# Cross-attention in 16 stages of half the queries instead of 8, with the exponentials two half blocks behind the maxima

### Which function is being tuned?

```python
def reference(x, ctx, mask, ...):       # x 1024x128, ctx 6404x128, mask 1024x6404
    q = einsum('bsd,hwd->bhsw', layernorm(x), Wq) + bq     # 16 heads of 8
    k = einsum('btd,hwd->bhtw', ctx, Wk) + bk
    v = einsum('btd,hwd->bhtw', ctx, Wv) + bv
    logits = where(mask, -1e8, einsum('bhsw,bhtw->bhst', q, k))
    attn = einsum('bhst,bhtw->bhsw', softmax(logits), v) / sqrt(8)
    x = x + einsum('bhsw,ohw->bso', attn, Wo) + bo
    # then x + mixture of experts: one shared and 7 routed (top 2), 352 wide, on layernorm(x)
```

### Which lines change?

A stage is now a pair of heads and half of the queries: 16 stages (`NU`) of 5 half blocks, each with four exponentials and two reductions. `LAG` is still 2, but counts half blocks: the maxima run one stage and two half blocks ahead. The maxima of a stage are stored by one DMA instead of four, in another layout. In the usual case (5 blocks, none mixed) TensorE's program is unrolled with fixed addresses and reads keys and values where they lie; GpSimd only splits the maxima. The general case, in loops with copies, is kept as another branch and does not run here. The output bank is evacuated and cleared 16 times instead of 8, and a weighted-values step takes both key tiles of a half block. The third half block of a stage uses the banks in the order a, b, c, b; the others a, b, c, a. `prob` has three groups instead of two. `max_all` is half as large and, with other small buffers, lies in memory that is free at the time. The diff is cut to this; the lines removed from `block_step`, `attention` and `exps` stand in the listing above.

```diff
--- before.py
+++ after.py
     LAG = 2
-    MINB = LAG + 2
+    MINB = 4
+    NU = NS * QC
+    FIRST = MINB - LAG
+    EB = 2 * MINB
...
-    m_scr = nc.dram_tensor("m_scr", (NS, PARTS, 32, 4, 32), BF16, kind="Internal").ap()
+    m_scr = nc.dram_tensor("m_scr", (NU, 32, 4, PARTS, 32), BF16, kind="Internal").ap()
...
-        RING = (0, 1, 2, 0, 1, 2, 0, 1)
         OB = 3
         MB = 4
+
+        def ring():
+
+            order, table = [0, 1, 2], []
+            for u in range(NU):
+                stage = []
+                for n in range(MINB + 1):
+                    a, b, c = order
+                    if n == FIRST:
+                        stage.append(((a, b, c, b), (u * (MINB + 1) + n) % 3))
+                        order = [a, c, b]
+                    else:
+                        stage.append(((a, b, c, a), (u * (MINB + 1) + n) % 3))
+                        order = [b, c, a]
+                table.append(stage)
+            return table
+
+        RING = ring()
...
-            for s in range(NS):
-                sp.wait_ge(max_split, 4 * (s + 1))
-                for b in range(4):
-                    sp.dma_start(m_scr[s, :, :, b, :].rearrange("j c q -> c j q"), max_p[32 * b:32 * b + 32, :, :]) \
-                        .then_inc(max_stored, 16)
-                sp.wait_ge(max_stored, 64 * (s + 1))
+            for u in range(NU):
+                s, c = divmod(u, QC)
+                sp.wait_ge(max_split, 4 * (u + 1))
+                sp.dma_start(m_scr[u, :, :, :, :].rearrange("c b j q -> b c (j q)"),
+                             max_p[:, :, :].rearrange("p j q -> p (j q)")).then_inc(max_stored, 16)
+                sp.wait_ge(max_stored, 16 * (u + 1))
                 for h in range(2):
                     r0 = h * HALF + MAX_ROW
-                    sp.dma_start(q_st[r0:r0 + PARTS, s, :],
-                                 m_scr[s, :, QT * h:QT * h + QT, :, :].rearrange("j t b q -> j (t b q)")) \
+                    sp.dma_start(q_st[r0:r0 + PARTS, s, c * 512:(c + 1) * 512]
+                                 .rearrange("j (t q) -> j t q", q=32),
+                                 m_scr[u, 4 * h:4 * h + 4, :, :, :].rearrange("t b j q -> j (t b) q")) \
                         .then_inc(max_in, 16)
-                if s + 2 < NS:
+                if c == 0 and s + 2 < NS:
                     passed(k_rest_in, nblk * (32 * (s + 2)))
                     sp.wait_ge(k_tail_in, 32 * (s + 2))
                     if s >= 2:
-                        passed(k_copied[1], nblk * (s - 1) + LAG)
+                        passed(sc_ready, nblk * (8 * (s - 1)) + 4 * EB)
                     load_tail(s + 2)
                     load_rest(s + 2)
...
+            def usual_path():
+                for u in range(NU):
+                    split_max(u)
+
+            with pool.If(general > 0):
+                general_path()
             with pool.Else():
-                attention(False)
+                usual_path()
...
+            def exps(u, n, e, used):
+
+                banks, group = RING[u][n]
+                act.wait_ge(pv_done, used)
+                for k in range(4):
+                    act.wait_ge(sc_ready, e * 4 + (k + 1))
+                    nc.scalar.activation(prob[:, group, k, :], PS[:, banks[k], :], ACT.Exp).then_inc(exp_done, 1)
+
+            def evacuate(u):
+
+                act.wait_ge(pv_done, nblk * (u + 1) + EB)
+                nc.scalar.activation(o_sb[:, u, :], PS[:, OB, :], ACT.Copy).then_inc(o_evac, 1)
+
+            for u in range(NU):
+                for n in range(FIRST):
+                    e = act.snap(nblk * u + (EB + n))
+                    exps(u, n, e, nblk * u + (EB + n - 2))
+                    if n == 0 and u:
+                        evacuate(u - 1)
+                with act.Fori(MINB, nblk) as it:
+                    e = act.snap(it + nblk * u + (MINB + FIRST))
+                    exps(u, FIRST, e, act.snap(it + nblk * u + again(act, it) * 2 + (MINB + FIRST - 2)))
+                for i in range(LAG):
+                    e = act.snap(nblk * (u + 1) + (EB - LAG + i))
+                    exps(u, FIRST + 1 + i, e, nblk * (u + 1) + (EB - LAG + i - 2))
+            evacuate(NU - 1)
...
-            def scores(s, e, b, c, masked):
-
-                e8 = pe.snap(e * 8)
-                if c == 0:
-                    pe.wait_ge(k_copied[b], e + 1)
-                    if masked:
-                        pe.wait_ge(mask_exp[b], e + 2)
+            def scores(u, n, it, e, b, masked):
+
+                s, c = divmod(u, QC)
+                banks = RING[u][n][0]
+                at = keys_of(it) + b * KT if isinstance(it, int) else 0
+                if not isinstance(it, int):
+                    pe.wait_ge(k_copied, nblk * u + it + (1 + MINB * (NU - 1 - u)))
+                if masked and b == 0:
+                    pe.wait_ge(mask_exp, e * 2 + 2)
                 for h in range(2):
-                    u = 4 * b + 2 * c + h
-                    if u >= 3:
-                        pe.wait_ge(exp_done, e8 + (u + 1))
-                    else:
-                        pe.wait_ge(exp_done, e8 + (2, 3, 1)[u])
-                    last = nc.tensor.matmul(PS[:, RING[u], :], k_exp[rows_of(h), b, :],
-                                            q_st[rows_of(h), s, c * 512:(c + 1) * 512], start=True, stop=not masked)
+                    k = 2 * b + h
+                    pe.wait_ge(exp_done, e * 4 + (k - (1 if n == FIRST and h else 2)))
+                    keys = k_buf[rows_of(h), s % 4, at:at + KT] if isinstance(it, int) \
+                        else k_exp[rows_of(h), b * KT:(b + 1) * KT]
+                    last = nc.tensor.matmul(PS[:, banks[k], :], keys, q_st[rows_of(h), s, c * 512:(c + 1) * 512],
+                                            start=True, stop=not masked)
                     if masked:
                         for t in range(4):
-                            last = nc.tensor.matmul(PS[:, RING[u], t * P:(t + 1) * P], m_exp[:, b, 4 * c + t, :],
+                            last = nc.tensor.matmul(PS[:, banks[k], t * P:(t + 1) * P], m_exp[:, b, t, :],
                                                     neg_ident[:, :], start=False, stop=t == 3)
                     last.then_inc(sc_ready, 1)
 
-            def max_scores(s, m, g, masked):
-
+            def max_scores(u, it, g, masked):
+
+                s, c = divmod(u, QC)
+                m = pe.snap(nblk * u + it)
+                at = keys_of(it) if isinstance(it, int) else 0
                 if g == 0:
-                    pe.wait_ge(k_max_copied, m + 1)
+                    if not isinstance(it, int):
+                        pe.wait_ge(k_max_copied, m + (1 + MINB * (NU - 1 - u)))
                     if masked:
-                        pe.wait_ge(mask_max, m + 2)
-                pe.wait_ge(max_done, m * 4 + (g + 1))
-                bank = MB + 2 * (g % 2)
+                        pe.wait_ge(mask_max, m + 1)
+                pe.wait_ge(max_done, m * 2 + (g + 1))
+                bank = MB + 2 * g
                 for t in range(2):
-                    q0 = (2 * g + t) * P
+                    q0 = (4 * c + 2 * g + t) * P
                     for h in range(2):
+                        keys = k_buf[rows_of(h), s % 4, at:at + BLK] if isinstance(it, int) else k_max[rows_of(h), :]
                         last = nc.tensor.matmul(PS[:, bank + h, t * BLK:(t + 1) * BLK],
-                                                q_st[rows_of(h), s, q0:q0 + P], k_max[rows_of(h), :],
+                                                q_st[rows_of(h), s, q0:q0 + P], keys,
                                                 start=True, stop=not masked)
                     if masked:
                         for h in range(2):
@@ -796,70 +836,121 @@
                                                     neg_ident[:, :], m_max[:, 2 * g + t, :], start=False, stop=True)
                 last.then_inc(sm_ready, 1)
 
-            def weighted_values(e, b):
-
-                pe.wait_ge(exp_done, e * 8 + (4 * b + 4 + 3))
-                pe.wait_ge(v_copied[b], e + 1)
-                for c in range(QC):
+            def weighted_values(u, n, it, e):
+
+                s = u // 2
+                pe.wait_ge(exp_done, e * 4 + 4)
+                if not isinstance(it, int):
+                    pe.wait_ge(v_copied, nblk * u + it + (1 + MINB * (NU - 1 - u)))
+                for b in range(2):
                     for h in range(2):
-                        g = 2 * h + c
-                        last = nc.tensor.matmul(PS[32 * g:32 * g + HW + 1, OB, :],
-                                                v_exp[:, b, h * (HW + 1):(h + 1) * (HW + 1)], prob[:, b, 2 * c + h, :],
+                        g = 2 * h + b
+                        values = v_all[:, (NB - 1 - it) * 2 + b, 2 * s + h, :] if isinstance(it, int) \
+                            else v_exp[:, b, h * (HW + 1):(h + 1) * (HW + 1)]
```

(228 more changed lines are left out.)

155 lines of the change are left out of this document (47 added, 108 removed).

### What does the profiler show before the change?

How to read it: one execution, slowest core, us unless ns; L and a number is a source line. 1 busy time by engine, 2 the same in 40 slices (tenths; PEclk the granted TensorE clock), 3 DMA queues, 4 the chain that set the end, 5 groups by cost and what they waited for, 6 DMA issues and landing times.

```text
span 488.4 us, 9972 instructions
## 1 busy us (share of the span) xinstructions
PE 390.1 (80%) x2953; PEld 213.6 (44%) x2965; DVE 313.7 (64%) x422; ACT 226.5 (46%) x407; POOL 78.3 (16%) x268
## 2 busy tenths in 40 slices
PE   3860944468989898988989887899428999999996
PEld 1640421112222222222222211189426898888886
DVE  7450359997989898998989840000668656564653
ACT  1300250036787878787787888810103323322321
POOL 8500000112322232232223222100000000000000
PEclk9766675558999999999999999975565999999999
DMA  8994011010000000000100002000000011111101
GB/s 256 316 371 170 16 25 30 0 26 2 13 13 4 24 2 26 0 26 1 28 0 4 3 9 84 0 1 0 0 0 1 2 44 44 44 44 44 44 0 43
DMA packets 23068, 21.49 MB, mean 44 GB/s; under 512 B 5736, under 2 KB 19992, under 8 KB 22904
## 3 DMA queue, kind: packets, MB, share of 16 engines
q1 hardware_dynamic: 20704, 18.14, 12.3%
q10 hardware_dynamic: 2184, 2.26, 1.4%
q0 software_dynamic: 144, 0.64, 0.3%
HBM read 17.60 MB, written 3.33 MB: 43 GB/s over the span
## 4 chain that ended last, share of the span: by engine, by line
PE 61%; DVE 12%; ACT 10%; DMA 7%; issue 5%; SPq 2%; ACTq 1%; DVEq 1%; POOL 1%; POOLq 0%
PE PS L914 14%; PE PS L806 14%; PE PS L771 10%; PE PS L925 9%; ACT ctx_all L615 9%; DVE max_all L1071 5%; PE PS L790 5%; PE PS L869 5%; DMA k_buf<-k_scr 3%; DMA k_scr<-o_sb 2%; PE PS L686 1%; DMA wv_sb<-in_wvT 1%; SPq L279 1%; PE PS L661 1%; PE PS L695 1%
## 5 line engine op out<-in xcount | busy, mean ns | idle before, releaser
L1071 DVE TENSOR_REDUCE max_all<-PS 128x1024 f32 x160 | 186.8, 1219 | 19.0 <-PE PS L790 18.4
L615 ACT ACTIVATE ctx_all<-PS 128x512 f32<-128x512 f32 x320 | 165.2, 604 | 41.8 <-PE PS L771 41.8
L771 PE MATMUL PS<-q_st,k_exp 52*128 52x512 bf16 x320 | 92.0, 393 | 23.4 <-ACT ctx_all L615 23.2
L790 PE MATMUL PS<-k_max,q_st 52*128 52x256 bf16 x640 | 77.8, 299 | 22.0 <-DVE max_all L1071 12.7
L806 PE MATMUL PS<-ctx_all,v_exp 128*9 128x512 f32 x640 | 84.5, 600 | 2.3 <-issue 1.5
L771 PEld LDWEIGHTS PS<-q_st,k_exp 52*128 52x128 bf16 x320 | 23.2, 94 | 123.9 <-ACT ctx_all L615 120.2
L914 PE MATMUL PS<-xn_parts,w_parts 128*128 128x512 f32 (+1 forms) x288 | 71.7, 406 | 1.1 <-DVE w_parts L1143 1.1
L646 ACT ACTIVATE v_all<-PS 128x512 f32<-128x512 f32 (+1 forms) x48 | 28.6, 597 | 70.1 <-PE PS L914 70.1
L914 PEld LDWEIGHTS PS<-xn_parts,w_parts 128*128 128x128 f32 (+1 forms) x288 | 52.2, 185 | 15.5 <-issue 1.2
L790 PEld LDWEIGHTS PS<-k_max,q_st 52*128 52x128 bf16 x640 | 29.1, 97 | 48.1 <-DVE max_all L1071 34.3
L1193 DVE TENSOR_TENSOR v_all<-v_all,PS 128x512 f32<-128x512 f32 (+1 forms) x48 | 32.5, 685 | 26.7 <-ACT v_all L646 26.7
(11 more groups left out here) (154 smaller groups left out, 217.1 us busy)
## 6 DMA issues: line engine op xcount, KB each, us to landing
k_buf<-in_mask SPq DMA_DIRECT2D x6, 1024.0 KB, 9.9
ctx_all<-in_ctxT SPq DMA_DIRECT2D x1, 2816.0 KB, 16.8
w_gu<-in_gu SPq DMA_DIRECT2D x8, 352.0 KB, 2.9
k_buf<-k_scr SPq DMA_DIRECT2D x12, 102.0 KB
w_dn<-in_dn SPq DMA_DIRECT2D x8, 128.0 KB, 2.8
k_scr<-o_sb ACTq DMA_DIRECT2D x1, 768.0 KB, 7.7
k_scr<-w_gu POOLq DMA_DIRECT2D x1, 624.0 KB, 8.5
x_sb<-in_x SPq DMA_DIRECT2D x1, 512.0 KB, 4.6
```

The lines of the kernel that those rows point to most:

```text
L615: nc.scalar.activation(prob[:, b, v, :], PS[:, RING[u], :], ACT.Exp).then_inc(exp_done, 1)
L771: last = nc.tensor.matmul(PS[:, RING[u], :], k_exp[rows_of(h), b, :], q_st[rows_of(h), s, c * 512:(c + 1) * 512], start=True, stop=not masked)
L790: last = nc.tensor.matmul(PS[:, bank + h, t * BLK:(t + 1) * BLK], q_st[rows_of(h), s, q0:q0 + P], k_max[rows_of(h), :], start=True, stop=n ...
L1071: nc.vector.tensor_reduce(max_all[:, bass.ds(it, 1), :] .rearrange("p n (h t) -> p (n h) t", h=2)[:, :, 2 * g:2 * g + 2], PS[:, bank:bank ...
```

### How fast was the old version?

| | before |
|---|---|
| median of 3 runs | 490.44 us |
| profiled execution, its own time | 490.07 us |
| its span | 488.4 us |
| TensorE, VectorE, ScalarE, GpSimd busy | 80%, 64%, 46%, 16% of the span |
| from 72 to 104 us (maxima alone) | VectorE 31.0 of 32 us busy, granted clock 0.50 |
| from 104 to 317 us (attention) | TensorE 185.1, VectorE 164.4, ScalarE 168.9, GpSimd 56.5 of 213 us busy, granted clock 0.98 |
| from 317 us (outputs, experts) | 171.4 us |

### What did the forecast say?

No engine is full; each waits for TensorE's in-order chain. First scores at 89.7 us, 15 stages 219, the last 12, low clock 2: attention ends near 323 to 326 us, some 6 later; kernel 497 us, range 481 to 516.

### Faster or slower?

Change in run time: +3.8%.

The changed kernel takes 510.4 us (median of 4 runs, 506.4 to 519.2) against 491.2 us for the kernel before beside it. The ratio is 1.038, with a 95% interval of 1.027 to 1.049: slower. The prediction said 497 us, within 481 to 516. Each median counts every execution, while a ratio and its interval leave out the slow ones, more than 1.5% above the fastest of their kernel (519.2 us here, 519.7 and 521.3 us with the plain bank order, 494.8 us with a lead of three).

What follows compares the result with a forecast made beforehand.

Steps and rivals of the forecast that it cites:

- The earlier start: Before attention's first exponentials: 10 reductions of 1.14 us instead of 20; first scores at 89.7 us, not 104.2, 14.5 us gained.
- The length of the trip: Maxima from last reduction through store and load to scores: 5.5 us, with half the maxima and one store issue.
- The way from a stage's first scores to its last reduction: Within each stage: 0.4 us to exponentials, 5.2 two half blocks, 2.7 to reductions' end, about 0.7 extras; together 9.0 us.
- The stage: Each attention stage takes about 14.6 us against 13.3 before, as TensorE waits for the maxima; 15 stages give 219 us.
- The clock: At the start of attention: 2 us added for the low clock.
- The last stage: At the end of attention: 12 us, added to the 219 us of the other 15 stages.
- The prediction's way to a faster kernel: Trip under 5 us, arithmetic worth 0.2 per half block: stages 13.3 or less, kernel 478; chance of over 1% faster 0.28.

### Why the time went up, and where the prediction fell short

The prediction reasoned that the maxima of every stage must travel through DRAM before its scores, that two half blocks no longer hide this trip, and that this costs more than the earlier start of the exponentials gains. That was right, and it is the main cause of the slowdown: TensorE waits 1.2 to 1.9 us for the maxima at the start of nearly every stage. With the maxima running three half blocks ahead instead of two, by one constant, the kernel took 487.8 us instead of 510.4, no measurable difference from the kernel before the change. The size was not right: the forecast was some 6 us more than before, and 19 us came. With the wait for the maxima removed altogether, so that the scores lack them, it took 484.0 us.

The sum, from the traces: between the first scores and the last evacuation the kernel before needs 215.7 us (104.2 to 319.9), the changed one 252.1 us (85.6 to 337.7), 36.4 more. A lead of three needs 227.8 us (88.8 to 316.6), so 24.3 of these hang on the short lead: 19.4 us are 15 direct waits for the load, the rest goes mainly with the low clock that follows some of them. The plain bank order (a, b, c, a in every half block) brings 227.8 down to 217.8 us (90.0 to 307.8), another 10.0: 0.5 us in each stage, and 2.2 us in the first one, where the low clock of the start ended 7.7 us after the first scores instead of 14.4. Why it ended earlier is open. The last 2.1 us are the rest of the difference to whole stages. Eight more evacuations and clears of about 0.5 us each would be 4 us, so whole stages spend some of that elsewhere. Against all this stands the earlier start, 13.7 us from the first reduction on. In these two executions, of 506.4 and 490.1 us, the maxima also began 4.9 us earlier and the part behind attention took 1.5 us less: 36.4 less these three is 16.3 us, the difference of the two.

Point by point:

- **The earlier start.** Said: 10 leading reductions instead of 20, and the first scores 14.5 us earlier. Measured from the first reduction to the first scores: 17.7 us instead of 31.4, a gain of 13.7, 0.8 less than said. That the maxima began at 67.9 us in this execution and at 72.8 in that of before is no gain: with the lead of three they began at 71.0, and the loading before them varies.
- **The length of the trip.** Said 5.5 us, measured 6.1. The store needs 2.2 us from its issue to the issue of the load. Putting one issue in place of four saved less than was counted: the completion of the transfer stays.
- **The way from a stage's first scores to its last reduction.** Said 9.0 us, measured 9.2 (197.73 to 206.96 us). It holds both extra terms, 0.52 for clear and evacuation and 0.48 for the bank order, 1.0 us together where 0.7 were said.
- **The stage.** Said 14.6 us (9.0 and 5.5 are 14.5), measured 15.2 to 15.8 at full clock, 15.36 in the one taken apart here. This is the first mis-sized term: 0.75 us in each of 15 stages is 11 us. Most of it is the trip, 0.6 us too short.
- **The clock.** The prediction allowed 2 us for the low clock at the start of attention and nothing for it later. This step failed. At the start it cost 3.2 us (a first stage of 18.6 us against 15.4). After the waits of 1.77 and 1.85 us the granted clock fell to half, and one stage took 16.55 us for it. The last stage took 16.6 us where 12 were said; with the lead of three, at a granted clock of 1.00, it takes 14.1, so some 2.5 us of the 4.6 are the clock's and 2.1 belong to a term that was put too small. In the kernel before the clock stays at 1.00 from 118 us to the end of attention. Runs of the changed kernel with a mean granted clock of 0.875 took 506.4 and 508.0 us, one with 0.852 took 512.7.
- **Address arithmetic.** Said, as an estimate, that fixed addresses might save 0.1 us for each half block. They saved nothing: a plain half block is 2.59 us in both traces. The prediction's way to a faster kernel, a trip under 5 us and 0.2 us saved for each half block, fails at both: the trip is 6.1 us, and nothing is saved. Of the 45 us of GpSimd's copies that went, TensorE had waited for 0.3 us.

Another explanation, that finer stages cost by themselves, is wrong for the outcome as a whole (the lead alone gives 22.6 us back) and right for a part of it: some 10 us in attention come from the bank order, the evacuations and the clears. The strongest argument for the lead comes from the other side: the old kernel with its 8 whole stages and a lead of one block took 538.8 us, against 490.0 us with its lead of two.

An edit that makes only the half blocks shorter can gain nothing. With the plain bank order and the lead of two the kernel took 517.9 us (median; 509.7 to 521.3) although its stages at full clock were 0.5 us shorter in the trace; the same order with the lead of three took 477.5 us, 10.3 less than that lead alone. What decides between the two is whether TensorE waits at the start of a stage. Why the wait brought the low clock in nine stages of the trace there and in two of the changed kernel's, no run tells apart.

### What carries over to other kernels?

When stages are made smaller, a latency that each stage pays once, here 6.1 us through DRAM, does not shrink with them: give the lead in microseconds, not in steps, and compare it with the trip, counting from the last result that starts it. Two half blocks hid 4.7 us, three hide 7.3. A short wait of TensorE costs more than it lasts if the clock falls with it, so time won elsewhere in a stage should be judged only once that wait is gone.

### What was not expected of the hardware?

The granted clock fell from 1.00 to 0.50 around waits of TensorE of only 1.1 to 1.9 us, between stages in which it was busy: with 2 of 14 such waits in the trace of the changed kernel and 9 of 14 in that with the plain bank order. In the old kernel with a lead of one block, where the waits were 3.2 to 4.1 us, it fell with 7 of 7. It came back 4 to 10 us after the stage's start, except in the last stage of that old kernel, which ended at the low clock. The Trainium skill, page "TensorE: Matmul & The Clock Gate", section "HAM oscillation — how this bites in real kernels", describes a kernel in which each wait for a DMA lets the clock fall so that the next tile starts cold; the waits of 3.2 to 4.1 us agree with it in every stage. Between 1.1 and 1.9 us the traces show either outcome after waits of the same length.
